# An attention and feed-forward layer on one core: masked key tiles first, an f32 lora step for the last pair, the index compared in place, and a new order of the instructions

## The chip, the cores and the metric

One core of one Trainium2 chip. The metric is the device time of one launch in microseconds. Half precision below means bf16. PE is TensorE, PEld its weight loads, DVE VectorE, ACT ScalarE, POOL GpSimd, SP the engine that issues the DMAs.

## The reference

One sequence of 2048 rows of 128 runs through an attention layer and a feed-forward layer, each with a layer norm before and after and a residual sum:

```python
x = x + _layernorm(attn(_layernorm(x)))          # 16 heads of 8, rotary positions, causal mask
x = x + _layernorm(ffn(_layernorm(x)))

# ffn
logits = x @ gate_W.T + gate_b                    # 8 experts
top1 = argmax(softmax(logits))
base = x @ wi_W.T + wi_b                          # 512 wide
for i in range(8):
    lora = (x @ lora_A[i].T) @ lora_B[i].T        # rank 4
    expert_out = relu(base + lora) @ wo_W.T + wo_b
    out = out + (top1 == i) * expert_out
```

Each row thus uses one expert's lora term. The kernel computes the 32 lora inputs of a row (8 experts, rank 4) together with the gate, and sets those of all other experts to zero, so that one product with the whole lora table gives the chosen expert's term.

## The kernel before

The 2048 rows are 16 tiles of 128, taken as 8 pairs of tiles (256 queries). A pair p needs the keys of pairs 0 to p. The heads form 4 groups of 4. A *round* is one pair of query tiles, one group and one pair of key tiles; `ROUNDS` lists them, for each p, for each group, for k from 0 to p. The round with k == p holds the diagonal and is masked, and is the last of its group.

Each round has two score tiles (letter S, L645: four bf16 matmuls with 64 rows each, two heads side by side in the array), two exponentials on ScalarE (X, L370, from one of three PSUM buffers into one of eight buffers `probs`), on masked rounds two selects on GpSimd (M, L739), and one value step (V, L664: f32 matmuls with 18 output columns, four heads side by side, that add up in `mixed`). The second key tile of a masked round needs only half of the queries. After the last round of two groups VectorE evacuates their half of `mixed` (L1183).

Ahead of it stands, for each pair, the preparation: layer norm and projection (letters 0, 1 for the first two pairs, F for the others: transposes L405, q and k L414, values L422), rotation and splitting of q and k into bf16 parts (G, on VectorE and ScalarE), and four transposes of the parts (T, L439), whose results VectorE and ScalarE copy to `qa` and `ka`. Before the scores of each pair, TensorE and VectorE read a flag that says whether the exponentials of this pair are safe without a row maximum (B); it is there when the pair's last copies are.

Behind it stands the output step of each pair (E): division, output projection, norm, gate, choice of the expert, hidden layer, second norm. For the pairs 0 to 6 it is woven into the rounds of later pairs. For pair 7 it is `tail_pe` and `tail_dve` (L527, L902), run alone, with warming matmuls (`warm`, L514, whose results nobody reads) in TensorE's waiting times. At the start `warm_head` (letter W) issues four of these after each of nine named steps of VectorE's preparation of pair 0.

The lora product splits both factors into three bf16 parts of which two sets are multiplied, 96 rows high: `select` (L1007) chooses the expert, masks the lora inputs into `um` and makes the parts in `us`; TensorE transposes them, VectorE copies them to `umT`, and two bf16 matmuls per 128 columns of the hidden layer add to what the hidden layer's f32 matmuls left in PSUM. An f32 matmul is two instructions in the trace, an f32 transpose one.

What runs when is written out: `ORDER` has one string for each engine, and each letter runs the next step of that chain. An engine runs its instructions in this order and waits in it. The expert's index is cast to f32 (`best`) and compared with 0 to 7 (`experts`):

```python
done(v.tensor_copy(best[:, :], idx[:, :, 0]))
after("best")
done(v.tensor_tensor(hot[:, :, :], experts[:, :].unsqueeze(1).to_broadcast([P, 2, E]),
                     best[:, :].unsqueeze(2).to_broadcast([P, 2, E]), ALU.is_equal))
```

## Time and profile before

| | us |
|---|---|
| median of 3 runs | 359.65 (358.42 to 359.72) |
| profiled execution | 359.6 |
| its span, first to last instruction | 357.8 |

| engine | busy us | share of the span |
|---|---|---|
| TensorE matmul | 327.5 | 92% |
| TensorE weight load | 188.1 | 53% |
| VectorE | 224.1 | 63% |
| ScalarE | 281.9 | 79% |
| GpSimd | 68.4 | 19% |

The mean granted clock of TensorE is 0.989 of full speed. A matmul's busy time holds its passage through the array too, so a row of one matmul is longer than its share in a stream of them: a stream is read from the time of many. Idle time of an engine that bounds nothing costs nothing.

### The profile page before, as it was taken

The numbers are of one execution on the slowest core, as the hardware profiler recorded it, in microseconds if no ns is written. First come the engines' busy times: TensorE is split into PE (matmuls) and PEld (weight loads), VectorE is DVE, ScalarE is ACT, GpSimd is POOL, SyncE is SP. The second block draws the span as 40 slices with busy tenths as digits, with TensorE's granted clock in tenths as the row PEclk, the third lists the DMA queues.
The fourth block names the chain that finished last, engine by engine and source line by source line (L and its number), as shares of the span: only waits on it lengthen the run. The fifth ranks groups of instructions, "written<-read, shape, count | busy, mean of one in ns | idle before, by whom it ended". The sixth has DMA issues, their size and how long they took to land.

```text
span 357.8 us, 10397 instructions
## 1 busy us (share of the span) xinstructions
PE 327.5 (92%) x4309; PEld 188.1 (53%) x4309; DVE 224.1 (63%) x780; ACT 281.9 (79%) x329; POOL 68.4 (19%) x115
## 2 busy tenths in 40 slices
PE   5787598899999899999999999999999999999883
PEld 3465354444565455554565555565556556556452
DVE  5888887987885684755367868446325434633463
ACT  1219779999878798989979889999899998998200
POOL 7101522224121130122102200102202202110210
PEclk9999879999999999999999999999999999999999
DMA  7200000000000000000000000000000000000000
GB/s 204 76 3 0 3 2 3 4 2 3 2 2 16 4 2 2 3 16 4 3 14 3 4 3 2 2 2 18 2 3 16 4 2 0 17 2 2 17 0 16
DMA packets 4262, 4.30 MB, mean 12 GB/s; under 512 B 784, under 2 KB 3216, under 8 KB 4208
## 3 DMA queue, kind: packets, MB, share of 16 engines
q1 hardware_dynamic: 4208, 3.55, 3.5%
q8 instruction: 37, 0.61, 0.7%
q14 instruction: 17, 0.14, 0.1%
HBM read 2.50 MB, written 1.05 MB: 10 GB/s over the span
## 4 chain that ended last, share of the span: by engine, by line
PE 63%; DVE 10%; issue 5%; ACT 2%; POOL 1%; DVEq 1%; POOLq 0%; ACTq 0%
PE mixed L664 29%; PE scores L645 15%; PE bench L508 4%; PE bench L499 4%; PE bench L439 2%; ACT probs L370 2%; PE bench L501 2%; PE bench L473 1%; PE bench L483 1%; PE bench L414 1%; PE bench L462 1%; PE bench L468 1%; PE bench L478 1%; DVE st L1044 1%; PE bench L489 1%
## 5 line engine op out<-in xcount | busy, mean ns | idle before, releaser
L370 ACT ACTIVATE probs<-scores 128x1024 f32<-128x1024 f32 (+1 forms) x288 | 258.6, 986 | 28.3 <-PE scores L645 25.3
L664 PE MATMUL mixed<-probs,va 128*18 128x256 f32 (+1 forms) x2304 | 138.5, 371 | 0.8 <-POOL probs L739 0.3
L645 PE MATMUL scores<-qa,ka 64*128 64x256 bf16 (+1 forms) x1152 | 84.2, 267 | 5.4 <-issue 3.8
L664 PEld LDWEIGHTS mixed<-probs,va 128*18 128x18 f32 x2304 | 57.6, 97 | 56.2 <-issue 15.5
L739 POOL TENSOR_SCALAR_AFFINE_SELECT probs<-probs 128x512 f32<-128x512 f32 x64 | 42.0, 672 | 162.7 <-ACT probs L370 162.6
L645 PEld LDWEIGHTS scores<-qa,ka 64*128 64x128 bf16 x1152 | 43.0, 94 | 45.6 <-issue 20.3
L697 POOL TENSOR_TENSOR rs<-ve,half 128x2 f32<-128x2 f32 x21 | 15.0, 715 | 96.4 <-DVE ve L1049 96.4
L1105 DVE TENSOR_SCALAR hid<-bench,wib_s 128x256 f32<-128x256 f32 x28 | 12.2, 478 | 23.5 <-PE bench L501 23.5
L439 PE MATMUL bench<-ident_b,parts 128*128 128x128 bf16 x224 | 17.4, 220 | 3.1 <-DVE qa L898 1.0
L517 PE MATMUL mixed<-rm_rows,ident_b 128*128 128x256 bf16 x92 | 15.8, 331 | 3.4 <-POOL future L714 2.4
L499 PE MATMUL bench<-hT,wi_s 128*128 128x256 f32 x56 | 18.1, 405 | 0.0
L439 PEld LDWEIGHTS bench<-ident_b,parts 128*128 128x128 bf16 x224 | 12.6, 98 | 10.4 <-issue 2.7
L508 PE MATMUL bench<-wff_s,hid 128*128 128x128 f32 x112 | 14.4, 281 | 0.0
L517 PEld LDWEIGHTS mixed<-rm_rows,ident_b 128*128 128x128 bf16 x92 | 10.1, 119 | 7.8 <-POOL future L714 2.4
L508 PEld LDWEIGHTS bench<-wff_s,hid 128*128 128x128 f32 x112 | 13.0, 191 | 2.1 <-issue 1.3
L414 PE MATMUL bench<-wqkv_s,xnT 128*128 128x256 f32 x28 | 10.7, 519 | 3.1 <-DVE xnT L779 3.1
L1110 DVE TENSOR_TENSOR fb<-bench,bias_s 128x256 f32<-128x256 f32 x7 | 3.0, 424 | 16.8 <-PE bench L508 16.8
L338 ACT CAST parts<-qk 128x512 bf16<-128x512 f32 x4 | 2.5, 621 | 11.9 <-DVE qk L826 11.9
L501 PE MATMUL bench<-umT,lora_s 96*128 96x256 bf16 x56 | 10.7, 272 | 0.0
L898 DVE COPY qa<-bench 128x1024 bf16<-128x1024 bf16 x14 | 9.6, 686 | 1.6 <-PE bench L439 1.3
L499 PEld LDWEIGHTS bench<-hT,wi_s 128*128 128x128 f32 x56 | 8.4, 189 | 3.4 <-issue 2.1
L1183 DVE COPY oa<-mixed 128x256 f32<-128x256 f32 x16 | 6.7, 420 | 4.4 <-PE mixed L664 4.4
(184 smaller groups left out, 338.8 us busy)
## 6 DMA issues: line engine op xcount, KB each, us to landing
...
oa<-lora_b SPq DMA_DIRECT2D x3, 64.0 KB, 4.0
y<-out_s SPq DMA_DIRECT2D x2, 64.0 KB, 1.6
```

The costliest lines, as they stand in the source:

```text
L370: act.activation(probs[n % NB][:, :, 0:used], scores[n % RING][:, :, 0:used], ACT.Exp, scale=SCALE)\
L414: mm = pe.matmul(m[:, 2 * D * t:2 * D * (t + 1)], xnT[:, t * P:(t + 1) * P], wqkv_s[:, 0:2 * D], start=True, stop=True)
L439: mm = pe.transpose(m[:, pair * P:(pair + 1) * P], parts[:, which, hd:hd + 2, :, :].rearrange("p h s d -> p (h s d)"), ident_b[:, :])
L499: pe.matmul(half_bank, wi_s[:, hidden], hT[:, :], start=True, stop=False)
L501: mm = pe.matmul(half_bank, lora_s[:, k, hidden], umT[:, k, :], start=False, stop=k == 1)
L508: mm = pe.matmul(m[:, t * P:(t + 1) * P], hid[:, f, t * P:(t + 1) * P], wff_s[:, f, :], start=(f == 0), stop=(f == FC - 1))
L517: nc.tensor.matmul(m[:, 0:2 * P], ident_b[:, :], rm_rows[:, :, :, :, :].rearrange("p a b c d -> p (a b c d)") [:, 0:2 * P], start=True, st ...
L645: mm = pe.matmul(scores[n % RING][:, bank, col:col + w], ka[lo:lo + HR, pair, kt * P:(kt + 1) * P], qa[lo:lo + HR, pair, q:q + w], start=T ...
L664: mm = pe.matmul(mixed[r.bank][32 * hd:32 * hd + GV, r.q_from[j]:r.q_from[j] + w], va[:, kt, r.g, hd, :], probs[n % NB][:, bank, col:col + w],
L697: pool.tensor_tensor(rs2[:, n, :], ve[:, n, :], half[:, :].to_broadcast([P, 2]), ALU.pow)\
L739: pool.affine_select(out=v, in_=v, compare_op=ALU.is_ge, fill=0.0, base=0, pattern=[[0, 2], [0, 2], [1, P]], channel_multiplier=-1).then_i ...
L1105: done(v.tensor_scalar(hid[:, f, :], bench[0][:, 2 * P * (f % 2):2 * P * (f % 2 + 1)], wib_s[:, f:f + 1], 0.0, ALU.add, ALU.max))
```

## The change

In each group the masked round comes first: k = 0 now takes the key tiles of the pair itself, the others follow from key tile 0 on; the masks on GpSimd and the wait of the values for them go by `masked` in place of `last`. In the tail the lora product is f32: VectorE writes the masked lora inputs four times side by side (`uq`), one f32 transpose for each tile puts the four copies on four groups of 32 partitions, and one f32 matmul of 32 rows for each 128 hidden columns reads its own group; the table lies four times in `oa`, loaded by four DMAs behind the store of pair 2. One semaphore count (`hid`) follows all four. The last product runs f = 0 and 1 for both tiles, then f = 2 and 3 for the first tile, then for the second. The choice of the expert compares the integer index without the cast, in all pairs. The start has 16 letters W in place of 9, four matmuls each, after other steps. `ORDER` is another one for all four engines (of the strings, the first lines stand below).

```diff
--- before.py
+++ after.py
@@ -56,15 +56,17 @@
 class Round:
 
 
+
     def __init__(self, n, p, g, k):
         self.n, self.p, self.g = n, p, g
         self.q0 = 2 * p
-        self.first, self.last = k == 0, k == p
+        self.first, self.last, self.masked = k == 0, k == p, k == 0
         self.opens = self.first and g == 0
 
         self.bank, self.begins, self.ends = g // 2, self.first and g % 2 == 0, self.last and g % 2 == 1
+        k = k - 1 if k else p
         self.kts = (2 * k, 2 * k + 1)
-        self.q_from = (0, P if self.last else 0)
+        self.q_from = (0, P if self.masked else 0)
 
     def width(self, j):
         return 2 * P - self.q_from[j]
@@ -81,7 +83,7 @@
             ROUNDS.append(Round(len(ROUNDS), _p, _g, _k))
 NR = len(ROUNDS)
 ROUND0 = [next(r.n for r in ROUNDS if r.p == p) for p in range(NP)]
-MASKED = [2 * sum(r.last for r in ROUNDS[:n + 1]) for n in range(NR)]
+MASKED = [2 * sum(r.masked for r in ROUNDS[:n + 1]) for n in range(NR)]
 
 
 KB = BANK // P
@@ -104,23 +106,24 @@
 
 ORDER = {
     "PE":
-        "00011FFWWTWWW1TTTFBSSWWWSTSWTSSTSVVTSBSSSFVSFVSSSTVVFSSSTSVVSTSVSTSSVFBFSSVSSTVSTVTVSSSESVESSVSS"
-        "TSSVESSVSFSVSSVSVSSBESSSEVVVSSSEVESSSVVSSSEVSSSEEVVSSSEVVSSSFVFSSVFSSSTVSSTVSTVTVSSSEBSSSEVVSSTS"
...
+        "0WW10011FWWWWTTTTWWFWWWWWWWWFBSSTTSSSTVSSVTSBSSSFVVSSTVVSSSFSVSSFVSTSSSTVVTVSFBSSSFSSVTVSSTVSESS"
+        "VSSEVESSVTSSSVFSSTVVFSSSVSSFBSSSVVSSTSVTSSSVVEVSESSSVVVESSSESSVESSSVEESSSVVESSVVFSSSTVSTVSSEBSSS"
...
     "DVE":
-        "N010N0GG10FGGF1GGGGTFGG1FBGTGGGTBFVGFGFVNGFGTVFGGTBFGGFGVTLEEGTGEVBEGFFEEEEVEGGEGEGENEEVFFFGTGTT"
...
+        "N010N10GG0F1GGGGFGG1TFGGFGBTGGGTVFGGBFVGGFNFVTGGFTBGFGFVGTGEEGELFVFTGFGGBFETVETEEEENEGEGVEGEEGFT"
...
     "ACT":
-        "GGGTTTGGGXXTXXXXXTGGXXXXXGXTXXXXXXXTXXGGXXXGXTXXXTXXXXXXXXXXXXXXXXXXXXXXXGXXXXXXXXXXXXXXXXXXXXXX"
...
+        "GGGTGTTGGTXXXXXTXXGGXXXXGXTXXXXXXXXXXTXGGXXXXGXTXXXXXXXXXXTXXXXXXXXXXXXXXXXXXGXXXXXXXXXXXXXXXXXX"
...
         "XXXXXXXXXXXXXXXXXXXXXXXXX",
     "POOL":
-        "NMMMMMMMMMMNMMMMMMMMMMEMMEMMMMMEMMMMMNEEMMMMEMMEMEMMMEMMEEMMMMMMEMMEEMMMEMEEMMEMMEEMMEMM",
+        "NMMMMMMMMMMMMMNMMMMMMMMMEMMMMEMMMMENMMMMEEMMMMEMMEEMMEMMMMEMMEMMMEMEEMMMMEEMEMMMEMMEEMME",
 }
 
 
@@ -188,7 +191,10 @@
         ab, a, x2 = sb("ab", [P, 2, D]), sb("a", [P, 2, D]), sb("x2", [P, 2, D])
         h, hT = sb("h", [P, 2, D]), sb("hT", [P, 2 * P])
         lg, top, idx = sb("lg", [P, 2, E + E * R]), sb("top", [P, 2, 8]), sb("idx", [P, 2, 8], U32)
-        best, hot = sb("best", [P, 2]), sb("hot", [P, 2, E])
+        hot = sb("hot", [P, 2, E])
+
+
+        uq, uqT, lora_q = y[:, :, :], xnT_[:, 0, :], oa[:, 0, 0:F]
         um, urest = sb("um", [P, 2, E * R]), sb("urest", [P, 2, E * R])
         us = sb("us", [P, 2, 2, P], BF16)
         umT = sb("umT", [3 * E * R, 2, 2 * P], BF16)
@@ -228,7 +234,7 @@
         rm_dve, rm_pe = sem("rm_dve"), sem("rm_pe")
         lora_set = sem("lora_set")
         LORA = 7
-        stored = sem("stored")
+        stored, lora_in = sem("stored"), sem("lora_in")
         fd = [Steps(sem(f"f_dve{n}"), "xa xb xnT qkb v") for n in range(2)]
         fp = [Steps(sem(f"f_pe{n}"), "xnT qkb v") for n in range(2)]
         gd = Steps(sem("g_dve"), "rc rs qk prod rest own part2 k3 q3 s room floor room2 inverse norms u most kmax "
@@ -238,17 +244,17 @@
         turned = Steps(sem("turned"), "0 1 2 3")
         out_act, out_dve = sem("rows_out_act"), sem("rows_out_dve")
         ed = Steps(sem("e_dve"), "rec y yT ab sa0 sb0 ma0 mb0 ve0 aa ab_ x2 sa1 sb1 ma1 mb1 ve1 "
-                                 "ha hb hT lg ta tb ia ib best hot um u1 ur u2 u3 umT h0 h1 h2 h3 fb "
+                                 "ha hb hT lg ta tb ia ib hot um u1 ur u2 u3 umT h0 h1 h2 h3 fb "
                                  "sa2 sb2 ma2 mb2 ve2 fa fb_ out")
         ep = Steps(sem("e_pool"), "r0 r1 r2")
         et = Steps(sem("e_pe"), "o yT attn hT gate umT h1 h3 f")
 
         td = Steps(sem("t_dve"), "rec y yT aba sta abb stb ma0 mb0 ve0 aa ab_ x2 sa1 sb1 ma1 mb1 ve1 ha hb hTb lga lgb "
-                                 "ta tb ia ib best hot um u1 ur u2 u3 umT h0 h1 fba sta2 fbb stb2 ma2 mb2 ve2 fa fb_ "
+                                 "ta tb ia ib hot um umT h0 h1 fba sta2 fbb stb2 ma2 mb2 ve2 fa fb_ "
                                  "outa outb")
         ta = Steps(sem("t_act"), "hTa h2 h3")
         tg = Steps(sem("t_pool"), "r0 r1 r2")
-        tp = Steps(sem("t_pe"), "o yT attna attnb hTa hTb gatea gateb umT h1 h3 fa fb")
+        tp = Steps(sem("t_pe"), "o yT attna attnb hTa hTb gatea gateb umT hid fa fb")
 
         block = ctx.enter_context(nc.Block())
 
@@ -321,6 +327,9 @@
             for j in range(NP - 1):
                 sp.wait_ge(ed.sem, ed.at(j, "out"))
                 sp.dma_start(out[2 * j:2 * j + 2].rearrange("t p d -> p t d"), out_s[:, :, :]).then_inc(stored, 16)
+                if j == 2:
+                    for k in range(4):
+                        sp.dma_start(lora_q[E * R * k:E * R * (k + 1), :], lora_b).then_inc(lora_in, 16)
             for t in range(2):
                 sp.wait_ge(td.sem, td.at(0, ("outa", "outb")[t]))
                 sp.dma_start(out[NT - 2 + t], out_s[:, t, :]).then_inc(stored, 16)
@@ -375,7 +384,7 @@
 
             act.wait_ge(tp.sem, tp.at(0, "hTa"))
             act.copy(hT[:, 0:P], score_banks[0][:, 0:P]).then_inc(ta.sem, 1)
-            act.wait_ge(tp.sem, tp.at(0, "h3"))
+            act.wait_ge(tp.sem, tp.at(0, "hid"))
             for f in (2, 3):
                 act.activation(hid[:, f, :], hidden_banks[f][:, 0:2 * P], ACT.Relu,
                                bias=wib_s[:, f:f + 1]).then_inc(ta.sem, 1)
@@ -519,10 +528,11 @@
 
         def warm_head():
 
-            for name in "rc rs qk prod rest part2 kmax c0 red".split():
-                nc.tensor.wait_ge(gd.sem, gd.at(0, name))
-                warm(4, mixed[0])
-                yield
+            for steps, names in ((fd[0], "xb xnT qkb"), (gd, "rc rs qk prod rest own part2 floor inverse u turn c3 row")):
+                for name in names.split():
+                    nc.tensor.wait_ge(steps.sem, steps.at(0, name))
+                    warm(4, mixed[0])
+                    yield
 
         def tail_pe():
 
@@ -565,32 +575,29 @@
             halves = [m[:, 0:2 * P] for m in hidden_banks]
             for f in range(FC):
                 pe.matmul(halves[f], wi_s[:, hidden[f]], hT[:, :], start=True, stop=False)
-            for name in ("hot", "u1", "ur"):
-                after(name)
-                warm(2, s3)
-            after("u3")
-            for k in range(2):
-                for t in range(2):
-                    mm = pe.transpose(s0.bitcast(BF16)[:, (2 * k + t) * P:(2 * k + t + 1) * P], us[:, t, k, :],
-                                      ident_b[:, :])
+            after("hot")
+            warm(2, s3)
+            after("um")
+            for t in range(2):
+                mm = pe.transpose(s0[:, t * P:(t + 1) * P], uq[:, t, :], ident[:, :])
             done(mm)
             warm(3, s3)
             after("umT")
+            pe.wait_ge(lora_in, 4 * 16)
             for f in range(FC):
-                for k in range(2):
-                    mm = pe.matmul(halves[f], lora_s[:, k, hidden[f]], umT[:, k, :], start=False, stop=k == 1)
-                if f % 2:
+                rows = slice(E * R * f, E * R * (f + 1))
+                mm = pe.matmul(halves[f], lora_q[rows, hidden[f]], uqT[rows, :], start=False, stop=True)
+            done(mm)
+            outs = (s1, s2)
+            for f, t in ((0, 0), (0, 1), (1, 0), (1, 1), (2, 0), (3, 0), (2, 1), (3, 1)):
+                if f < 2 and t == 0:
+                    after(f"h{f}")
+                elif t == 0:
+                    pe.wait_ge(ta.sem, ta.at(0, f"h{f}"))
+                mm = pe.matmul(outs[t][:, 0:P], hid[:, f, t * P:(t + 1) * P], wff_s[:, f, :],
+                               start=(f == 0), stop=(f == FC - 1), skip_group_check=True)
+                if f == FC - 1:
                     done(mm)
-            for f in range(FC):
-                if f < 2:
-                    after(f"h{f}")
-                else:
-                    pe.wait_ge(ta.sem, ta.at(0, f"h{f}"))
-                for t, m in enumerate((s1, s2)):
-                    mm = pe.matmul(m[:, 0:P], hid[:, f, t * P:(t + 1) * P], wff_s[:, f, :],
-                                   start=(f == 0), stop=(f == FC - 1), skip_group_check=True)
-                    if f == FC - 1:
-                        done(mm)
 
         def row_max_pe(pe, p):
             q0, tiles = 2 * p, 2
@@ -651,7 +658,7 @@
             def all_values():
                 for r in ROUNDS:
                     pe.wait_ge(probs_ready, 2 * r.n + 2)
-                    if r.last:
+                    if r.masked:
                         pe.wait_ge(masked, MASKED[r.n])
                     if r.opens:
                         pe.wait_ge(fd[r.p % 2].sem, fd[r.p % 2].at(r.p // 2, "v"))
@@ -733,7 +740,7 @@
             def masks():
                 for n in range(2 * NR):
                     r, w = ROUNDS[n // 2], ROUNDS[n // 2].width(n % 2)
-                    if r.last:
+                    if r.masked:
                         pool.wait_ge(probs_ready, n + 1)
                         v = probs[n % NB][:, :, 0:2 * w].rearrange("p b (k s) -> p b k s", s=w)[:, :, :, 0:P]
                         pool.affine_select(out=v, in_=v, compare_op=ALU.is_ge, fill=0.0, base=0,
@@ -957,11 +964,17 @@
             done(v.max(top[:, 0, :], lg[:, 0, 0:E]))
             after("lgb")
             done(v.max(top[:, 1, :], lg[:, 1, 0:E]))
-            select(done, after)
+            choose(done, after)
+            after("hot")
+            for t in range(2):
+                ins = v.tensor_tensor(uq[:, t, :].rearrange("p (q e r) -> p q e r", q=4, r=R),
+                                      lg[:, t, E:E + E * R].rearrange("p (e r) -> p e r", r=R).unsqueeze(1)
+                                      .to_broadcast([P, 4, E, R]),
+                                      hot[:, t, :].unsqueeze(1).unsqueeze(3).to_broadcast([P, 4, E, R]), ALU.mult)
+            done(ins)
             from_pe("umT")
-            done(v.tensor_copy(umT[:, :, :],
-                               s0.bitcast(BF16)[0:3 * E * R, 0:4 * P].rearrange("p (k t) -> p k t", k=2)))
-            from_pe("h1")
+            done(v.tensor_copy(uqT, s0[:, 0:2 * P]))
+            from_pe("hid")
             for f in range(2):
                 done(v.tensor_scalar(hid[:, f, :], hidden_banks[f][:, 0:2 * P], wib_s[:, f:f + 1], 0.0,
                                      ALU.add, ALU.max))
@@ -1004,17 +1017,20 @@
             return (heads, rec[:, :, :].rearrange("p t (c o h) -> p (t c) o h", c=2, o=2),
                     y[:, :, :].rearrange("p t (c o h d) -> p (t c) o h d", c=2, o=2, d=HD))
 
-        def select(done, after):
+        def choose(done, after):
 
             v = nc.vector
             for t in range(2):
                 after(("ta", "tb")[t])
                 done(v.max_index(idx[:, t, :], top[:, t, :], lg[:, t, 0:E]))
             after("ib")
-            done(v.tensor_copy(best[:, :], idx[:, :, 0]))
-            after("best")
             done(v.tensor_tensor(hot[:, :, :], experts[:, :].unsqueeze(1).to_broadcast([P, 2, E]),
-                                 best[:, :].unsqueeze(2).to_broadcast([P, 2, E]), ALU.is_equal))
+                                 idx[:, :, 0:1].to_broadcast([P, 2, E]), ALU.is_equal))
+
+        def select(done, after):
+
+            v = nc.vector
+            choose(done, after)
             after("hot")
             done(v.tensor_tensor(um[:, :, :].rearrange("p t (e r) -> p t e r", r=R),
                                  lg[:, :, E:E + E * R].rearrange("p t (e r) -> p t e r", r=R),
```

## Rows read from the trace of the kernel before

**Rows 1.** Windows: stretch, its length, busy us of PE, PEld, DVE, ACT, POOL, clock

```profile
50.00:85.00 35.00, 32.28 (x478) 17.23 (x476) 30.44 (x98) 34.09 (x43) 9.41 (x14) 1.00 0.01 3
85.00:330.00 245.00, 240.22 (x3382) 135.55 (x3380) 141.02 (x506) 220.62 (x245) 40.08 (x60) 1.00 0.02 5
```

**Rows 2.** Windows of 2 us around the fall of the clock, same columns

```profile
42.00:44.00 2.00, 1.05 (x10) 0.54 (x12) 0.78 (x3) 2.00 (x5) 0.01 (x1) 0.62 0.02 4
44.00:46.00 2.00, 2.00 (x18) 0.75 (x22) 2.00 (x5) 2.00 (x3) 0.62 (x1) 0.50 0.00 0
46.00:48.00 2.00, 2.00 (x19) 1.22 (x12) 1.85 (x5) 1.68 (x4) 1.08 (x2) 0.50 0.00 0
48.00:50.00 2.00, 2.00 (x23) 0.77 (x23) 0.71 (x2) 0.18 (x1) 0.37 (x1) 0.68 0.00 0
```

**Rows 3.** Timeline of TensorE at the start: start, us, engine, line, operation, count

```profile
10.35 2.05 PE L414 MATMUL bench<-wqkv_s,xnT 128*128 128x256 f32 x4 [0.61 <-DVE xnT L779]
...
21.30 1.91 PE L517 MATMUL mixed<-rm_rows,ident_b 128*128 128x256 bf16 x8
23.00 1.06 PE L439 MATMUL scores<-ident_b,parts 128*128 128x128 bf16 x8
```

**Rows 4.** Timeline of TensorE and ScalarE, pair 1's first scores and after

```profile
42.95 1.63 PE L645 MATMUL scores<-qa,ka 64*128 64x256 bf16 x12 [2.13 <-issue]
...
46.87 2.07 PE L414 MATMUL bench<-wqkv_s,xnT 128*128 128x256 f32 x4
...
50.27 1.02 ACT L370 ACTIVATE probs<-scores 128x1024 f32<-128x1024 f32 x1 [2.09 <-PE scores L645]
...
50.59 0.62 PE L439 MATMUL bench<-ident_b,parts 128*128 128x128 bf16 x8
```

**Rows 5.** Timeline of the tail, from the index to the last products

```profile
346.46 0.17 DVE L1014 CAST best<-idx 128x2 f32<-128x2 uint32 x1
346.67 0.17 DVE L1016 TENSOR_TENSOR hot<-experts,best 128x16 f32<-128x16 f32 x1
...
348.23 0.40 PE L574 MATMUL scores<-ident_b,us 128*128 128x128 bf16 x4
...
349.14 0.39 PE L581 MATMUL bench<-umT,lora_s 96*128 96x256 bf16 x2 [0.19 <-DVE umT L962]
...
349.79 0.48 DVE L966 TENSOR_SCALAR hid<-bench,wib_s 128x256 f32<-128x256 f32 x1 [0.71 <-PE scores L581]
...
350.33 1.86 PEld L590 LDWEIGHTS scores<-wff_s,hid 128*128 128x128 f32 x16 [0.42 <-DVE hid L966]
```

**Rows 6.** Timeline of the tail, the rows nearest to the new steps

```profile
336.71 0.49 DVE L932 TENSOR_TENSOR y_s<-scores,rec 128x128 f32<-128x128 f32 x2
...
337.25 0.44 PE L547 MATMUL scores<-ident,y_s 128*128 128x128 f32 x2 [0.64 <-DVE y_s L932]
...
346.05 1.03 PE L567 MATMUL scores<-hT,wi_s 128*128 128x256 f32 x4
```

**Rows 7.** Groups by line and shape, TensorE: busy us, mean ns

```profile
L567 PE MATMUL scores<-hT,wi_s 128*128 128x256 f32 x4 | 1.0, 379 | 0.0
```

**Rows 8.** Timeline, the end of the attention

```profile
330.54 3.65 PE L664 MATMUL mixed<-probs,va 128*18 128x256 f32 x64
...
331.72 1.51 ACT L370 ACTIVATE probs<-scores 128x1024 f32<-128x1024 f32 x2 [0.38 <-PE mixed L664]
...
334.46 0.85 PE L664 MATMUL mixed<-probs,va 128*18 128x256 f32 x16 [0.28 <-POOL probs L739]
```

**Rows 9.** Page, DMA issues: count, KB each, us from issue to landing

```profile
oa<-lora_b SPq DMA_DIRECT2D x3, 64.0 KB, 4.0
```

**Rows 10.** Timeline of VectorE at the start

```profile
15.24 0.42 DVE L779 COPY xnT<-scores 128x256 f32<-128x256 f32 x1
...
27.02 0.69 DVE L898 COPY qa<-scores 128x1024 bf16<-128x1024 bf16 x1 [0.83 <-PE scores L439]
...
29.95 0.69 DVE L839 TENSOR_TENSOR rest<-qk,parts 128x512 f32<-128x512 f32 x1 [1.30 <-ACT parts L338]
```

More of the change, by code:

```diff
@@ L112 @@
-        "SSEVSSEVSSSVVESSSESSVVSSSESSVEESSSVVSSSEVSSEVESSVVSSSVVSSVSSEVESSSVSSVVESSSESSVSESSSVEESSSVVVVV",
+        "0WW10011FWWWWTTTTWWFWWWWWWWWFBSSTTSSSTVSSVTSBSSSFVVSSTVVSSSFSVSSFVSTSSSTVVTVSFBSSSFSSVTVSSTVSESS"
+        "VSSEVESSVTSSSVFSSTVVFSSSVSSFBSSSVVSSTSVTSSSVVEVSESSSVVVESSSESSVESSSVEESSSVVESSVVFSSSTVSTVSSEBSSS"
+        "VESSVTSSSVVSTVSSSTVESSSEVVTSSSVVESSSEVSSSEVSSSEESSVVSSSEVVESSSEVVSSSVVSSBFSSSVVESSSEVSSVVESSSEVS"
+        "EVSSSEESSSFSVSESSVVVSSSEVVSESSSFVTSSSVFVSSSFVSSFSVSSTVSSTVVTSSSVVVSSSBTSSVSSEVESSSVVSVESSSEVSSSE"
@@ L113 @@
+        "VSSSEESSVVSSSEVVESSSEVTSSVSSVVSSSVESSVESVSSSVVESSSEVSSSESSVEESSSTVSTVSSSEVVESSSEBSVSSVSVSSVSSEVV"
+        "SSSEVVSSSVVESSSESSVSSESSVVSSSVVSSEESSSVSESVVSSESSVVSSESSVVSSVSSVVSSVESSSEVSSSVVVESSSESVSSESSVEES"
+        "SSVVVV",
     "DVE":
-        "N010N0GG10FGGF1GGGGTFGG1FBGTGGGTBFVGFGFVNGFGTVFGGTBFGGFGVTLEEGTGEVBEGFFEEEEVEGGEGEGENEEVFFFGTGTT"
-        "TBGEGEVTETEFTEEETEEGGEVEEEEEBEFEVEEEEEEEFGEEGGEGEFVTFETFGFGFETGTBEGGGEVTETTEEGEGEEEEEVTEEEEEEEEB"
-        "EEEEVEEEEEEEEEEEEEVEEEEEEEEEEEV",
+        "N010N10GG0F1GGGGFGG1TFGGFGBTGGGTVFGGBFVGGFNFVTGGFTBGFGFVGTGEEGELFVFTGFGGBFETVETEEEENEGEGVEGEEGFT"
@@ L121 @@
+        "XXXXXXXXXXXXXXXXXXXXXXXXXXXXXXGXXXXXXXXXXXXXXXXXXXXXXXXXXXXXXXXXXXXXXXXGXXXXXXXXXXXXXXXXXXXXXXXX"
+        "XXXXXXXXGXXXXXXXXXXXXXXXXXXXXXXXXXXXXXXXXXXXXXXXXXXXXXXXXXXXXXXXXXXXXXXXXXXXXXXXXXXXXXXXXXXXXXXX"
         "XXXXXXXXXXXXXXXXXXXXXXXXX",
     "POOL":
-        "NMMMMMMMMMMNMMMMMMMMMMEMMEMMMMMEMMMMMNEEMMMMEMMEMEMMMEMMEEMMMMMMEMMEEMMMEMEEMMEMMEEMMEMM",
+        "NMMMMMMMMMMMMMNMMMMMMMMMEMMMMEMMMMENMMMMEEMMMMEMMEEMMEMMMMEMMEMMMEMEEMMMMEEMEMMMEMMEEMME",
 }
```

7 lines of the change are left out of this document (2 added, 5 removed).

## The prediction

> **What bounds the kernel now.** I read the busy shares by stretch first. From 85 to 330 us TensorE is busy 240.22 of 245 us and ScalarE 220.62; from 50 to 85 it is the other way round, ScalarE 34.09 of 35 and TensorE 32.28 [rows 1]. So three regimes follow one another: a start, in which pair after pair of query tiles is prepared by a chain through VectorE, ScalarE and TensorE; a stretch bound by ScalarE's exponentials; and the long rest, bound by TensorE. After that comes a tail for the last pair alone, in which each engine waits for the one before it.
>
> In the long rest the work of TensorE decides. I counted the runs of equal letters in its order: 352 before, 350 after, and the scores, values, transposes and feed-forward steps are the same in number. Nothing is saved there unless a stall goes, and of 245 us only 4.78 are idle [rows 1]. So I look for the change at the two ends.
>
> The granted clock is the second view. It is 0.62, 0.50, 0.50 and 0.68 in the four stretches from 42 to 50 us [rows 2], where TensorE had little to do just before, while it waited for the last tiles of pair 1. That is 2 x (0.38 + 0.50 + 0.50 + 0.32) = 3.4 us of full-clock work lost. The matmuls' own rows show the lower level (1.2 GHz) earlier too: four matmuls for q and k take 2.05 us at 10.35 and 2.07 at 46.87, and eight warming matmuls 1.91 us at 21.30 [rows 3, 4].
>
> **The change, part by part.**
>
> *The tail.* (a) The cast of the index goes: 346.46 to 346.67, -0.21 [rows 5]. The comparison then reads an integer; between 0 and one more operation of its size (+0.17), and I take 0, since the cast itself is no dearer than the comparison. (b) From the start of the comparison to the transposes it now takes 348.23 - 346.67 = 1.56 us [rows 5]. After, the comparison (0.21 to its successor) is followed by two products of 128 elements; the two 128x128 products of the same line at 336.71 took 0.49 [rows 6]; with 0.05 to TensorE 0.75, so -0.81. (c) Two f32 transposes took 0.44 and the four bf16 ones 0.40 [rows 5, 6]: +0.04. The copy behind them has 256 f32 in place of 512 bf16; nothing in the rows speaks for a difference, 0. (d) The eight bf16 lora matmuls, of which four must be done before VectorE starts, hold it 349.79 - 349.14 = 0.65 us [rows 5]. After, four f32 calls, each two instructions with a weight load of its own, must all be done. No row shows f32 in four row groups. If weight loads set the pace, as in the last product (16 in 1.86, 0.116 each [rows 5]), the last starts after 7 x 0.116 = 0.81, and with 0.38 for itself (the 256 columns of the hidden layer [rows 7]) and 0.04 to VectorE it is 1.23: +0.58. From below, values in four column groups: 64 f32 matmuls in 3.65 us, 0.057 each [rows 8], makes 0.82, +0.17. From above, one after the other as in the hidden layer (four in 1.03, so (1.03 - 0.38) / 3 = 0.217 [rows 6]), makes 1.94, +1.29. I take +0.58, as these loads have the 128 f32 columns of the rows at 350.33; the 18 columns of the values are further off. (e) The sums in another order let VectorE begin two instructions earlier: 2 x 0.116 = -0.23. The second tile's sum is then ready when VectorE has done with the first, so nothing takes this back. In all -0.21 - 0.81 + 0.04 + 0.58 - 0.23 = -0.63, between -1.05 and +0.25.
>
> Where values show four groups side by side, the Trainium skill (TensorE: Matmul & The Clock Gate, "Measured speedup vs the span model") goes further: it has four tiles of 32 rows take hardly longer than one, with 3.07 times the speed measured. No run so far shows it for f32 with row groups; by the estimate from that page of the Trainium skill the tail would be over half a microsecond shorter than with my term.
>
> *Masked tiles first.* The last round of all now has no mask. Before, values of four rounds end at 330.54 + 3.65 = 334.19, but the last round waits for GpSimd's two selects until 334.46 [rows 8], so 0.27 goes. It doesn't get shorter than that: the last exponentials end at 331.72 + 1.51 = 333.23, and the unmasked round's second one takes 1.02 [rows 4] where the masked took about half, so they end near 333.75, still inside the values that TensorE has to do. The masked tiles' saved columns only change place. I take -0.25, from -0.3 to +0.5, the latter if the four trailing rounds in place of five leave TensorE waiting for the last exponential. Inside the order each masked round waits for GpSimd at the start of its group rather than at its end; the order puts other rounds between, so 0. The bank that opens there waits for its evacuation beside this.
>
> *The index comparison in the other seven pairs* is one short VectorE operation less in a stretch where VectorE is busy 141.02 of 245 us [rows 1]: 0. *Four more DMAs* stand on SP's queue behind the store of pair 2; a 64 KB load of this table lands in 4.0 us [rows 9], and the next store and the tail come far later: 0.
>
> *The new order at the start.* Against it: eight warming matmuls and pair 1's transposes are now issued ahead of pair 0's q and k. At the lower clock that is 8 x 0.24 = 1.9 plus some 0.4, of which 0.61 fills idle time before 10.35 [rows 3]; pair 0 comes about 1.5 us later. For it: VectorE's waits of 0.83 and 1.30 at 27.02 and 29.95 [rows 10] go, as it does pair 1's step meanwhile and ScalarE makes pair 1's first copy before pair 0's last rows; and pair 1's copy of 0.42 at 15.24 moves into the wait for q and k [rows 10]. That is 2.55 against 1.5, near 1.0 us earlier at pair 1's first scores, now 42.95 [rows 4], if ScalarE keeps up; I take half, -0.5. Then the q and k matmuls of pair 3 (2.07 us at 46.87) stand ahead of scores, and ScalarE waits 2.09 us until 50.27 [rows 4]. In the new order eight score tiles come before them. TensorE must still do them, later and beside ScalarE's busy stretch; of the 2.09 I take a third, -0.7. What is next late there is ScalarE. Sum -1.2. The ends are those of the two rivals on the clock, below. Of the 64 warming matmuls (36 before) none stands behind the first scores any more, where 16 stood.
>
> *Sum.* The profiled execution took 359.6 us, its span 357.8; the median of the runs is 359.65, as good as the same. 359.6 - 0.63 - 0.25 - 1.2 = 357.5.
>
> **The rivals.**
>
> *The lower clock goes altogether* (faster). The order after pair 1's first scores is denser, and if the clock isn't lowered there, the 3.4 us come back except for the 0.7 counted and some that ScalarE's bound swallows: about 2 more, 355.5. Against it: TensorE's idle time before those scores, 2.13 us [rows 4], remains, and the warming matmuls before it go.
>
> *The lower clock comes sooner* (slower). Without the 16 warming matmuls between pair 0's scores, the clock could fall before pair 1's transposes. These follow each other through ScalarE and VectorE, eight transposes taking 1.06 at the lower clock [rows 3] and 0.62 at the higher [rows 4]: 4 x 0.44 = 1.8. With the 1.5 us of pair 0 then uncovered: 359.6 - 0.88 + 1.8 + 1.5 = 362.0. It decides if the granted clock is at a half before pair 1's first transposes; a fall only after its last ones costs no more than now.
>
> *The lora calls run one after the other*: +1.29 for +0.58, so 358.2. *They run side by side*, as the values in column groups do: +0.17, so 357.1. This second is the rule of the Trainium skill named above (TensorE: Matmul & The Clock Gate), which no run so far shows for row groups.
>
> *The new order gives nothing at the start*, because ScalarE's stretch from 50 to 85 us absorbs what comes earlier, or new stalls give it back: 359.6 - 0.88 = 358.7.
>
> **How the numbers follow.** Forecast 0.28 (its own range 356.8 to 358.3), clock kept 0.20, clock lost sooner 0.13, lora in sequence 0.12, lora side by side 0.10, no gain at the start 0.17. Half a percent, 1.8 us, is about what a measurement of this kernel can tell from no change, so faster means below 357.85. To it go two thirds of the forecast, the clock kept and most of lora side by side: 0.45. Slower is the earlier fall of the clock and a little besides: 0.15. The rest, 0.40, is no difference. The range from 354.9 to 360.2 leaves out the slower case and the best of the clock case.
>
> **What would show it.** Tail: from the comparison to the first hidden row on VectorE 0.21 + 0.49 + 0.05 + 0.48 + 0.47 + 1.23, some 2.9 us, where it now takes 349.79 - 346.67 = 3.1 [rows 5]; the lora matmuls' spacing, 0.06, 0.12 or 0.22 us, tells which price holds. End of attention: no select between the last exponential and the last values. Start: pair 0's first scores some 1.5 us later, pair 1's near 42.5; ScalarE without a wait of 2 us near 50; the granted clock from 30 to 50 us decides between forecast and rivals. The forecast is wrong if pair 1's scores come after 44 us, or if the long stretch has more idle time than 5 us.

## The result

The kernel after takes 357.14 us (median of 7 runs, 355.63 to 358.12) where the one before took 359.51 (median of 7 runs, 358.05 to 359.72): 0.9939 of the time, with a 95% interval of 0.9909 to 0.9968. That ratio is 2.2 us or 0.6% faster. The profiled execution of after took 358.08 us, its span 356.4; it is one of the longer ones of its runs, so the profiles show a difference of 1.4 us (357.8 to 356.4) and the medians one of 2.4.

Where the 1.4 us of the spans lie can be read from VectorE's 16 evacuations of finished value sums (two for each pair). They are milestones: all values up to there are done. The 4th, the 8th and the last cut both spans into four pieces. Timeline of VectorE, before and then after:

```profile
68.69 0.42 DVE L1183 COPY oa<-mixed 128x256 f32<-128x256 f32 x1
...
128.06 0.42 DVE L1183 COPY oa<-mixed 128x256 f32<-128x256 f32 x1
...
335.37 0.42 DVE L1183 COPY oa<-mixed 128x256 f32<-128x256 f32 x1 [2.13 <-PE mixed L664]
```

```profile
67.12 0.43 DVE L1199 COPY oa<-mixed 128x256 f32<-128x256 f32 x1 [1.40 <-PE mixed L671]
...
127.67 0.42 DVE L1199 COPY oa<-mixed 128x256 f32<-128x256 f32 x1
...
334.71 0.42 DVE L1199 COPY oa<-mixed 128x256 f32<-128x256 f32 x1 [1.13 <-PE mixed L671]
```

| piece | before | after | change | predicted |
|---|---|---|---|---|
| start to 4th evacuation | 68.69 | 67.12 | -1.57 | -1.2 |
| 4th to 8th | 59.37 | 60.55 | +1.18 | 0 |
| 8th to last | 207.31 | 207.04 | -0.27 | -0.25 |
| last to the end of the span | 22.43 | 21.69 | -0.74 | -0.63 |

Two rows of the table came as predicted, the start came better, and the new loss is in a stretch to which the prediction gave nothing. The first two rows are those of one execution each, and executions differ there: tail_only (below), whose start is that of before, has its 4th evacuation at 67.23 and its 8th at 126.63, 1.46 and 1.43 us ahead of before. So what the new order is worth is read further down from many runs (order_only), not from these two rows.

**The start.** Timeline of TensorE and ScalarE of after:

```profile
9.59 1.92 PE L526 MATMUL mixed<-rm_rows,ident_b 128*128 128x256 bf16 x8
...
11.73 1.16 PE L423 MATMUL bench<-wqkv_s,xnT 128*128 128x256 f32 x4
...
30.65 0.51 PE L652 MATMUL scores<-qa,ka 64*128 64x256 bf16 x8 [1.17 <-issue]
...
32.84 1.03 PE L448 MATMUL bench<-ident_b,parts 128*128 128x128 bf16 x8 [1.10 <-ACT ka L368]
...
34.99 1.03 PE L448 MATMUL bench<-ident_b,parts 128*128 128x128 bf16 x8
...
37.94 0.62 PE L448 MATMUL bench<-ident_b,parts 128*128 128x128 bf16 x8
...
42.29 0.51 PE L652 MATMUL scores<-qa,ka 64*128 64x256 bf16 x8 [3.51 <-issue]
...
47.07 1.02 ACT L379 ACTIVATE probs<-scores 128x1024 f32<-128x1024 f32 x1 [1.00 <-PE scores L652]
```

Pair 0's q and k take 1.16 us here, where they took 2.05 at 10.35 before [rows 3]. VectorE reads them at 13.00 for 12.51 before, 0.49 us later and not 1.5, and by pair 0's first scores this is made up (30.65 for 30.71). The eight warming matmuls ahead of q and k are neither enough for the 1.16 nor needed for it: order_only has them too and takes 1.91; masks_first, with the start of before, takes 1.10 without them. Timeline of TensorE, order_only and then masks_first (both described below):

```profile
11.37 1.91 PE L420 MATMUL bench<-wqkv_s,xnT 128*128 128x256 f32 x4
```

```profile
10.13 1.10 PE L400 MATMUL bench<-wqkv_s,xnT 128*128 128x256 f32 x4 [0.61 <-DVE xnT L765]
```

When the clock rises there differs from execution to execution. Pair 0's first scores start at 29.46 to 31.05 us in the five traces with the start of after (after_again, order_only, lora_one_group and last_masked_late besides itself), and at 28.18 to 30.71 in the four with the start of before (before_warm, tail_only and masks_first besides itself). The trace of before is the latest of its four, so the profiled pair can't tell how much later pair 0 comes.

Pair 1's first scores stand at 42.29 (before 42.95 [rows 4]). ScalarE's wait near 50 us is halved, 1.00 for 2.09. Between the two pairs' first scores the transposes at 32.84 and 34.99 take 1.03 for 0.62: the granted clock was 0.62 from 32 to 34 us and 0.53 from 34 to 36.

**The clock and the long stretch.** Windows of after, columns as in [rows 1]:

```profile
42.00:44.00 2.00, 1.29 (x13) 0.74 (x14) 1.97 (x5) 2.00 (x5) 0.77 (x1) 0.68 0.00 0
44.00:46.00 2.00, 2.00 (x22) 0.88 (x25) 1.91 (x4) 2.00 (x5) 1.41 (x2) 0.50 0.05 12
46.00:48.00 2.00, 2.00 (x40) 1.19 (x36) 1.12 (x5) 1.00 (x3) 0.00 (x0) 0.97 0.00 0
...
62.00:64.00 2.00, 1.57 (x8) 1.03 (x8) 1.97 (x5) 2.00 (x4) 0.65 (x2) 0.80 0.04 8
64.00:66.00 2.00, 2.00 (x18) 0.73 (x20) 1.73 (x4) 2.00 (x4) 0.76 (x1) 0.50 0.00 0
66.00:68.00 2.00, 1.90 (x32) 0.90 (x28) 0.81 (x4) 0.57 (x2) 0.00 (x0) 0.85 0.00 0
...
85.00:330.00 245.00, 241.11 (x3389) 134.71 (x3386) 137.16 (x499) 221.79 (x246) 42.38 (x61) 1.00 0.02 7
```

The granted clock falls at 42 to 48 us, where 2 x (0.32 + 0.50 + 0.03) = 1.7 us of full-clock work are lost for the 3.4 before, and now again at 62 to 68, for 2 x (0.20 + 0.50 + 0.15) = 1.7. From 85 to 330 us TensorE idles 3.89 us where it idled 4.78 [rows 1].

The +1.18 lies between the 4th and the 8th evacuation. Windows of that piece, before and then after:

```profile
68.69:128.06 59.37, 56.58 (x810) 31.40 (x807) 45.94 (x154) 52.46 (x61) 14.01 (x20) 1.00 0.02 5
```

```profile
67.12:127.67 60.55, 57.59 (x824) 32.25 (x824) 47.35 (x160) 52.66 (x60) 15.20 (x20) 1.00 0.02 4
```

TensorE idles 2.79 us there before and 2.96 after, so 0.17 of the +1.18 is idle time and 1.01 is work. TensorE's groups by line show the work: count, then busy us and mean ns, then idle time ahead. Before and then after:

```profile
L645 PE MATMUL scores<-qa,ka 64*128 64x256 bf16 (+1 forms) x224 | 16.4, 264 | 1.1 <-ACT probs L370 0.9
L439 PE MATMUL bench<-ident_b,parts 128*128 128x128 bf16 x62 | 4.8, 220 | 0.4 <-DVE ka L898 0.4
```

```profile
L652 PE MATMUL scores<-qa,ka 64*128 64x256 bf16 (+1 forms) x228 | 17.0, 264 | 1.7 <-ACT probs L379 1.5
L448 PE MATMUL bench<-ident_b,parts 128*128 128x128 bf16 x72 | 5.6, 220 | 0.9 <-DVE va L800 0.9
```

The new order does ten more of the preparation's transposes here (+0.8 us) and four more score matmuls (+0.6). By the order it is one step T, eight transposes, and one step S more; the other two transposes fall on this side because VectorE evacuates the 4th only at 68.69 before, 0.61 us after the last values end at 68.08. The same groups from the start to the 4th evacuation show where the transposes came from, 77 before and 67 after:

```profile
L439 PE MATMUL bench<-ident_b,parts 128*128 128x128 bf16 x77 | 6.0, 220 | 2.3 <-DVE qa L898 1.0 <-ACT ka L359 0.9 <-DVE qkb L787 0.3
```

```profile
L448 PE MATMUL bench<-ident_b,parts 128*128 128x128 bf16 x67 | 6.1, 241 | 1.1 <-ACT ka L368 1.1
```

By this count half of the lead of 1.57 us at the 4th evacuation was work put off, not work saved.

**The tail.** Timeline of after, from the comparison on:

```profile
345.80 0.17 DVE L1027 TENSOR_TENSOR hot<-experts,idx 128x16 f32<-128x16 f32 x1
346.01 0.49 DVE L970 TENSOR_TENSOR y_s<-lg,hot 128x128 f32<-128x128 f32 x2
...
346.25 0.59 PE L577 MATMUL mixed<-hT,wi_s 128*128 128x256 f32 x2
...
346.68 0.38 PE L526 MATMUL scores<-rm_rows,ident_b 128*128 128x256 bf16 x2
...
346.90 0.38 PE L582 MATMUL scores<-ident,y_s 128*128 128x128 f32 x2
...
347.32 0.42 DVE L976 COPY xnT<-scores 128x256 f32<-128x256 f32 x1 [0.82 <-PE scores L582]
...
347.80 0.48 PE L589 MATMUL bench<-xnT,oa 32*128 32x256 f32 x1 [0.19 <-DVE xnT L976]
...
347.80 0.48 PE L589 MATMUL scores<-xnT,oa 32*128 32x256 f32 x2
...
347.82 0.48 PE L589 MATMUL mixed<-xnT,oa 32*128 32x256 f32 x1
...
348.12 0.37 PE L589 MATMUL bench<-xnT,oa 32*128 32x256 f32 x1
...
348.58 0.48 DVE L979 TENSOR_SCALAR hid<-bench,wib_s 128x256 f32<-128x256 f32 x1 [0.84 <-PE mixed L589]
...
350.76 0.29 DVE L983 TENSOR_TENSOR fb<-scores,bias_s 128x128 f32<-128x128 f32 x1 [1.30 <-PE scores L597]
```

The comparison follows the index without a cast. The products end at 346.50, but their transposes start at 346.90: on TensorE, whose instructions go in order, the hidden layer's last part (346.25) and two warming matmuls (346.68) stand ahead. Four first halves of the lora calls start within 0.02 us of each other, and the step takes 348.58 - 347.80 = 0.78 us. From the first hidden row to the first sum it is 2.18. Before it was 352.20 - 349.79 [rows 5] = 2.41:

```profile
352.20 0.29 DVE L970 TENSOR_TENSOR fb<-scores,bias_s 128x128 f32<-128x128 f32 x1 [1.53 <-PE scores L590]
```

### The profile page after: what moved, and what is told of

It reads as the page before. It is cut to its first block, busy times and chain, and to the rows that moved or that the text cites. A ratio compares the mean times of both kernels' runs of the same rounds, so it can differ in the third digit from the quotient of the medians.

```text
span 356.4 us, 10428 instructions
## 1 busy us (share of the span) xinstructions
PE 326.4 (92%) x4331; PEld 188.5 (53%) x4331; DVE 220.4 (62%) x769; ACT 282.3 (79%) x329; POOL 70.1 (20%) x115
## 4 chain that ended last, share of the span: by engine, by line
PE 72%; DVE 14%; issue 6%; ACT 6%; DMA 1%; POOL 1%; DVEq 0%; POOLq 0%; ACTq 0%
PE mixed L671 33%; PE scores L652 18%; ACT probs L379 4%; PE bench L508 4%; PE bench L517 4%; PE bench L448 3%; PE bench L510 2%; PE bench L423 2%; PE bench L492 1%; PE bench L482 1%; PE bench L471 1%; DVE xn L782 1%; DVE rs L826 1%; DVE rc L822 1%; DMA xs<-x 1%
## 5 line engine op out<-in xcount | busy, mean ns | idle before, releaser
L652 PE MATMUL scores<-qa,ka 64*128 64x256 bf16 (+1 forms) x1152 | 85.8, 269 | 9.9 <-issue 5.3
L746 POOL TENSOR_SCALAR_AFFINE_SELECT probs<-probs 128x512 f32<-128x512 f32 x64 | 43.3, 694 | 165.7 <-ACT probs L379 165.6
L526 PE MATMUL mixed<-rm_rows,ident_b 128*128 128x256 bf16 x120 | 18.3, 311 | 3.4 <-POOL future L721 2.4
L448 PE MATMUL bench<-ident_b,parts 128*128 128x128 bf16 x224 | 18.2, 226 | 2.4 <-ACT ka L368 1.1
L526 PEld LDWEIGHTS mixed<-rm_rows,ident_b 128*128 128x128 bf16 x120 | 12.6, 110 | 7.5 <-POOL future L721 2.4
L1116 DVE COPY umT<-bench 96x512 bf16<-96x512 bf16 x7 | 2.9, 421 | 12.2 <-PE bench L498 12.2
```

The source lines that it names most:

```text
L448: mm = pe.transpose(m[:, pair * P:(pair + 1) * P], parts[:, which, hd:hd + 2, :, :].rearrange("p h s d -> p (h s d)"), ident_b[:, :])
L526: nc.tensor.matmul(m[:, 0:2 * P], ident_b[:, :], rm_rows[:, :, :, :, :].rearrange("p a b c d -> p (a b c d)") [:, 0:2 * P], start=True, st ...
L652: mm = pe.matmul(scores[n % RING][:, bank, col:col + w], ka[lo:lo + HR, pair, kt * P:(kt + 1) * P], qa[lo:lo + HR, pair, q:q + w], start=T ...
L746: pool.affine_select(out=v, in_=v, compare_op=ALU.is_ge, fill=0.0, base=0, pattern=[[0, 2], [0, 2], [1, P]], channel_multiplier=-1).then_i ...
```

## The experiments

All ratios are to the kernel before on the same chip, with 95% intervals.

**The change in halves.** tail_only is the old order (its warming matmuls too) and the old place of the masks with the new last pair and the uncopied index; order_only is after with the old last pair.

```diff
 tail_only, against after
-        self.first, self.last, self.masked = k == 0, k == p, k == 0
+        self.first, self.last = k == 0, k == p
...
-        k = k - 1 if k else p
...
     "PE":
-        "0WW10011FWWWWTTTTWWFWWWWWWWWFBSSTTSSSTVSSVTSBSSSFVVSSTVVSSSFSVSSFVSTSSSTVVTVSFBSSSFSSVTVSSTVSESS"
+        "00011FFWWTWWW1TTTFBSSWWWSTSWTSSTSVVTSBSSSFVSFVSSSTVVFSSSTSVVSTSVSTSSVFBFSSVSSTVSTVTVSSSESVESSVSS"
...
```

> The kernel before with the new last pair alone (f32 lora in four row groups, sums in the other order, index uncopied everywhere), old order and masks last. Theory, the parts add up: from the end of the last values to the last instruction it took 22.49 us before and 21.76 after, so about -0.7 of 359.5: 358.8. Rival, the tail's gain is noise and all of it came from the order: 359.5, tail again near 22.5 us.

```diff
 order_only, against after
-                rows = slice(E * R * f, E * R * (f + 1))
-                mm = pe.matmul(halves[f], lora_q[rows, hidden[f]], uqT[rows, :], start=False, stop=True)
-            done(mm)
+                for k in range(2):
+                    mm = pe.matmul(halves[f], lora_s[:, k, hidden[f]], umT[:, k, :], start=False, stop=k == 1)
+                if f % 2:
+                    done(mm)
...
```

> The changed kernel with the old last pair (bf16 lora in parts, old order of the sums), but the new order, masked tiles first and the index uncopied. Theory, the parts add up: 357.1 + 0.7 = 357.8, that is 1.7 us under the kernel before, with pair 1's first scores near 42.3 us. Rival, the start gives nothing: 359.2, only the select at the end of the attention and the cast saved.

tail_only: 358.01 us for 359.51, 0.9967 (0.995 to 0.9985). order_only: 357.5 for 359.51, 0.9949 (0.992 to 0.9978). Both halves gain, and their product 0.9916, which counts the cast twice, lies within the interval of the whole. From the last evacuation to the end it is 355.6 - 333.92 = 21.68 us in tail_only, as in after, and 355.3 - 333.09 = 22.21 in order_only, which has only the cast of the new tail.

order_only is 1.8 us faster than before (0.8 to 2.9 by its interval). Without some 0.2 for the cast and 0.3 for the end of the attention, about 1.3 us are left for the new order at the start. In its profile the 4th evacuation stands at 65.23, 3.46 us earlier than before, and the stretch to the 8th takes 60.82: +1.45 on the old order, of the same kind as in after.

**The warming matmuls.** no_head_warm leaves out the 64 warming matmuls of the letters W but keeps their waits; they make nothing of the result.

```diff
                     nc.tensor.wait_ge(steps.sem, steps.at(0, name))
-                    warm(4, mixed[0])
                     yield
```

> The changed kernel whose 16 letters W keep their waits but issue no warming matmul (64 fewer; they are no part of what is computed). Theory, they hold up the clock where the preparation runs through TensorE: without them the q, k matmuls and the transposes of pairs 0 and 1 run at 1.2 GHz, some 2 to 4 us more until pair 1's first scores: 358.5 to 361. Rival, they only fill time in which TensorE waits for VectorE: 357.1 within 0.5, first scores of pair 1 near 42.

It is no slower but takes 356.04 us, 0.9919 (0.9887 to 0.995). Its granted clock is 0.50 from 28 to 36 us, so the trigger of the rival "the lower clock comes sooner" is there in full, and pair 1's first scores come at 41.66 all the same, before those of after at 42.29. This early fall doesn't delay them.

warm_between goes the other way, with 40 more: 8 ahead of pair 0's scores, 8 between its transposes, 24 in the wait for pair 1's last tiles.

```diff
-        "0WW10011FWWWWTTTTWWFWWWWWWWWFBSSTTSSSTVSSVTSBSSSFVVSSTVVSSSFSVSSFVSTSSSTVVTVSFBSSSFSSVTVSSTVSESS"
+        "0WW10011FWWWWTTTTWWFWWWWWWWWFwwBSSTwwTSSSTVSSVTSwwwwwwBSSSFVVSSTVVSSSFSVSSFVSTSSSTVVTVSFBSSSFSSVTVSSTVSESS"
...
+            for n in range(10):
+                if n < 4:
+                    warm(4, mixed[1])
+                else:
+                    nc.tensor.wait_ge(probs_ready, 6)
+                    warm(4, score_banks[4])
+                yield
```

> The changed kernel with 40 more warming matmuls in TensorE's idle time: 8 ahead of pair 0's first scores, 8 between its transposes, 24 while it waits for pair 1's flag. Theory, the falls of the granted clock at 32 to 36 and 43 to 46 us cost what they take from TensorE: clock 1.00 from 30 to 50 us, 1 to 2 us less, 355.1 to 356.1. Rival, ScalarE's stretch bounds there: clock 1.00 and no gain, 357.1 within 0.5, or the added matmuls delay the transposes: 357.6.

355.68 us, 0.9899 (0.9874 to 0.9925). The granted clock is 1.00 from 16 us on, pair 1's first scores come at 42.12, and the 4th evacuation stands at 64.46. That is 67.12 - 64.46 = 2.66 us ahead of after. no_head_warm, whose clock is low earlier but 1.00 from 40 us, has its 4th at 63.89.

The traces of nine runs with the new order, those of the runs below among them, agree on what a fall costs. Time from pair 1's first scores to the 4th evacuation, by the falls of the granted clock in it:

| falls after 40 us | runs | us |
|---|---|---|
| none | no_head_warm, warm_between, warm_and_tail, warm_and_tail_again | 22.23 to 22.36 |
| one, near 42 | order_only, lora_one_group, last_masked_late | 23.53 to 23.58 |
| two, near 42 and 62 | after, after_again | 24.83 to 24.91 |

Each fall takes about 1.7 us of full-clock work and costs 1.2 to 1.3 us of time. The falls before 36 us leave no mark: no_head_warm has one and warm_between has none. The second fall costs 1.0 us up to the 8th evacuation (85.38 and 85.46 us from pair 1's first scores, for 84.37 to 84.40).

before_warm puts the same 24 warming matmuls into the kernel before, in its wait for pair 1's tiles.

```diff
-        "00011FFWWTWWW1TTTFBSSWWWSTSWTSSTSVVTSBSSSFVSFVSSSTVVFSSSTSVVSTSVSTSSVFBFSSVSSTVSTVTVSSSESVESSVSS"
+        "00011FFWWTWWW1TTTFBSSWWWSTSWTSSTSVVTSwwwwwwBSSSFVSFVSSSTVVFSSSTSVVSTSVSTSSVFBFSSVSSTVSTVTVSSSESVESSVSS"
...
+                nc.tensor.wait_ge(probs_ready, 6)
+                warm(4, score_banks[4])
```

> The kernel before with 24 warming matmuls more, in TensorE's wait of 2.1 us for pair 1's flag, and nothing else. Theory, the fall of the granted clock behind this wait is a loss of its own: clock 1.00 from 40 to 50 us, ScalarE's wait of 2.09 us near 50 gone or halved, 1.5 to 2.5 us less: 357.0 to 358.0. Rival, ScalarE's stretch swallows it: clock 1.00 and 359.5 within 0.5.

358.51 us for 358.77, 0.9986 (0.9969 to 1.0003), although its clock is 1.00 from 36 us. The 3.4 us of full-clock work that the prediction read from [rows 2] are worth at most 0.3% there, 1.1 us. The 4th evacuation comes 0.86 us earlier (67.83 for 68.69), less than the 1.46 by which tail_only differs with the same start. ScalarE, busy 34.09 of the 35 us that follow [rows 1], fits as the one that swallows them; no run shows it.

**The last pair.** lora_one_group puts the four lora calls into one row group; it uses the same 32 rows for all four, which leaves the arithmetic as it was.

```diff
-                rows = slice(E * R * f, E * R * (f + 1))
+                rows = slice(0, E * R)
```

> The changed kernel whose four f32 lora calls all read the first group of 32 partitions, which holds the same copy. Theory, groups side by side are what made the step short (0.78 us to VectorE): in one group the eight instructions follow each other by 0.21 us, 1.9 us to VectorE, 1.1 us more in the tail. Rival, the step is short for another reason, such as quick weight loads of 32 rows: 0.8 us again, or 1.2 if the loads set the pace.

Timeline of lora_one_group (one execution):

```profile
347.00 0.69 PE L589 MATMUL bench<-xnT,oa 32*128 32x256 f32 x2 [0.19 <-DVE xnT L976]
347.54 1.02 PE L589 MATMUL scores<-xnT,oa 32*128 32x256 f32 x4
348.40 0.59 PE L589 MATMUL mixed<-xnT,oa 32*128 32x256 f32 x2
...
349.03 0.48 DVE L979 TENSOR_SCALAR hid<-bench,wib_s 128x256 f32<-128x256 f32 x1 [2.08 <-PE mixed L589]
```

The step takes 349.03 - 347.00 = 2.03 us instead of 0.78: one after the other the calls cost about what the upper bound of the prediction said (1.94). Four row groups are 2.6 times as fast. The execution took 359.4 us; the clock fell in its tail too (0.62 from 350 to 352 us, the last product 2.98 us for 2.05), so its total says nothing of the step.

warm_and_tail is warm_between with the cover of the tail's transposes taken away: the last quarter of the hidden layer's product goes behind them, and the five warming matmuls around them go.

```diff
-            for f in range(FC):
+            for f in range(FC - 1):
                 pe.matmul(halves[f], wi_s[:, hidden[f]], hT[:, :], start=True, stop=False)
-            after("hot")
-            warm(2, s3)
             after("um")
...
-            warm(3, s3)
+            pe.matmul(halves[FC - 1], wi_s[:, hidden[FC - 1]], hT[:, :], start=True, stop=False)
```

> The kernel of the run warm_between whose tail issues the last quarter of the hidden layer's product behind the two f32 transposes and drops the five warming matmuls around them. Theory, since the tail's transposes stood 0.4 us behind that product and two warming matmuls, 0.3 to 0.4 us less from the last values to the end, 21.4 us in place of 21.76; the whole 355.3. Rival, the moved product then holds up the lora matmuls, or the clock falls: 21.8 us or more.

Timeline of warm_and_tail:

```profile
343.45 0.17 DVE L1035 TENSOR_TENSOR hot<-experts,idx 128x16 f32<-128x16 f32 x1
...
344.20 0.44 PE L590 MATMUL scores<-ident,y_s 128*128 128x128 f32 x2
...
344.48 0.60 PE L592 MATMUL mixed<-hT,wi_s 128*128 128x256 f32 x2
...
345.94 0.48 DVE L987 TENSOR_SCALAR hid<-bench,wib_s 128x256 f32<-128x256 f32 x1 [0.84 <-PE mixed L597]
```

Now comparison to transposes takes 344.20 - 343.45 = 0.75 us, the value of the prediction's step, for 1.10 in after, and the tail from the last evacuation to the end 353.7 - 332.35 = 21.35 for 21.69. 355.41 us for 358.77, 0.9917 (0.9888 to 0.9946).

**The masks.** last_masked_late is after with the mask of the very last group back in its last round; masks_first is the kernel before with nothing but the masked rounds first (GpSimd's letters sorted to fit).

```diff
 last_masked_late, against after
+        late = p == NP - 1 and g == G - 1
+        if late:
+            self.masked = k == p
...
-        k = k - 1 if k else p
+        if not late:
+            k = k - 1 if k else p
```

> The changed kernel with the mask of the last group of the last pair at its end again, as before; all other groups have it first. Theory, only this end gives the gain of masks first: the last values wait for GpSimd's two selects again, their end 0.2 to 0.3 us later against the start of the last three score tiles (4.41 us after, so 4.6 to 4.7). Rival, ScalarE's last exponentials decide and the time is the same: 4.4 us.

Timeline of last_masked_late (one execution, 356.93 us):

```profile
329.33 2.79 PE L675 MATMUL mixed<-probs,va 128*18 128x256 f32 x48
...
331.12 1.27 POOL L750 TENSOR_SCALAR_AFFINE_SELECT probs<-probs 128x512 f32<-128x512 f32 x2 [0.20 <-ACT probs L383]
...
332.54 0.85 PE L675 MATMUL mixed<-probs,va 128*18 128x256 f32 x16 [0.42 <-POOL probs L750]
```

The values end at 333.39, 4.71 us after the last score tiles start at 328.68; in after it is 334.64 - 330.23 = 4.41. The wait for the selects is back with 0.42 us and costs 0.30: the prediction's -0.25 from the other side, in one execution.

```diff
 masks_first, against before
-        self.first, self.last = k == 0, k == p
+        self.first, self.last, self.masked = k == 0, k == p, k == 0
...
+        k = k - 1 if k else p
...
-        self.q_from = (0, P if self.last else 0)
+        self.q_from = (0, P if self.masked else 0)
...
```

> The kernel before with masked tiles first and nothing else; the orders of the other engines are the old ones, GpSimd's letters are sorted anew, as its selects come earlier. From the evacuation that ends pair 1 to that which ends pair 3 it took 59.37 us before and 60.55 to 60.82 in the new order. Theory, the new order and not the place of the mask costs this: 59.4 us again, and from the end of pair 3 to the last evacuation 0.3 us less than 207.31. Rival, values wait for the selects at the start of each group: 60.5 us or more.

362.82 us for 358.73, 1.011 (1.0085 to 1.0135): slower by 4 us. Its 4th evacuation is at 67.58; to the 8th it takes 60.02 us, and from there to the last 210.56 where before took 207.31. Waits of 128 to 338 us (total us, times, longest), before and then masks_first:

```profile
ACT probs L370 <- PE scores L645: 16.4, 30, 2.2
...
PEld scores L645 <- ACT probs L370: 10.6, 30, 0.5
```

```profile
ACT probs L356 <- PE scores L631: 19.5, 29, 2.1
...
PEld scores L631 <- ACT probs L356: 13.8, 40, 0.7
```

Scores wait 3.2 us longer for exponentials to free their banks, and exponentials 3.1 us longer for scores. Which of the two begins the loss isn't shown; the values' group idles 0.2 us in this stretch, so it isn't that values wait for the selects. Put first without a new order, the masked rounds cost more than the whole change brings. The reverse, the new order with all masks last, wasn't tried.

**Both versions once more, on one chip.** after_again is after, warm_and_tail_again is warm_and_tail.

> The changed kernel as it is, beside the next one on one chip. 357.1 us, between 355.6 and 358.1 as the granted clock falls once or twice between 30 and 68 us.

> The kernel of the run warm_and_tail once more, beside the changed kernel on one chip. Theory, the clock holds from 20 us on and the tail is 0.35 us shorter: 355.4 us, 1 to 2 us under the changed kernel. Rival, the difference of the two was one of chips: within 0.5 us of it.

after 357.07 us, 0.9939 (0.9917 to 0.9962); warm_and_tail 355.24, 0.9887 (0.9862 to 0.9911). The intervals don't meet: the version with more warming and the uncovered transposes beats both kernels, by some 1.8 us the one after and 3.5 the one before.

## Why the prediction came out as it did

The total (357.5 predicted, 357.14 measured, within the range) is better than its parts. Three of its terms missed, and the two in the tail, of opposite sign, nearly cancel.

- **Cast, -0.21.** Held: from the start of the last index search to the comparison it is 0.20 us (345.60 to 345.80), before 0.40 (346.27 to 346.67).
- **Comparison to transposes, 1.56 to 0.75.** Failed: 1.10. The products took the 0.49 of the price; "with 0.05 to TensorE" was wrong. What ran on TensorE beside the old, longer chain was cover there and became the new wait, 0.35 us. warm_and_tail shows it: with the product moved behind the transposes and the warming matmuls left out the step is 0.75.
- **Lora calls, +0.58.** Failed in size: 0.78 us in place of 1.23, so +0.13. The weight loads don't set the pace, the nearest row (the same 128 columns) was the wrong neighbour, and the further one, values in four column groups, was right (+0.17). This is the rival "side by side": the four calls start within 0.02 us, and against one group the step is 2.03 / 0.78 = 2.6 times as fast. The Trainium skill (TensorE: Matmul & The Clock Gate, "Measured speedup vs the span model") has 3.07 times for four tiles of 32 rows with 512 columns; the trace agrees in kind, for f32 and 256 columns.
- **Sums in another order, -0.23.** Held: -0.23.
- **End of attention, -0.25.** Held: 0.30 the other way round in last_masked_late, one execution.
- **"Inside the order each masked round waits for GpSimd ..., so 0".** Values don't wait for the selects in masks_first either, but the first place costs 4 us with the old order; the prediction gave the masks' place no price of its own and had no row for one.
- **Start, -1.2.** The sign and the milestones held (pair 1's scores at 42.29, near 42.5; ScalarE's wait 1.00 for 2.09; VectorE's waits of 0.83 and 1.30 gone), and the 1.3 us that the ratio of order_only leaves are near the -1.2, within an interval of some 1 us on either side. "Pair 0 comes about 1.5 us later" is open: it is 0 in the profiled pair, but the trace of before is the latest of four there. The term took the level of the clock at q and k as given, and they ran at either level with both starts. "Nothing is saved there" is true of the long stretch, but more can be put into it, and this term failed: ten transposes more between 68 and 128 us take back half of what the 4th evacuation had gained. Start and stretch to the 8th together bring -0.39 in the profiled pair (128.06 to 127.67), and in order_only 128.06 - 126.05 = 2.0; the trace of after has the second fall of the clock, that of order_only doesn't.
- **The clock rivals.** Their price was wrong in both. The fall at 42 to 50 us was worth 3.4 us of TensorE's work but at most 1.1 us of time (before_warm); an early fall was to cost 3.3 us and cost none (no_head_warm). In the new order the clock is worth more: each fall after 40 us costs 1.2 to 1.3 us, and warm_between has its 4th evacuation 2.66 us earlier. The prediction didn't have a second fall at 62 us.

What stays open: where the clock falls differs from execution to execution, and no run here says why. The difference of the medians (2.4 us) exceeds that of the profiled pair (1.4) by 1.0 us, which is what the second fall in the trace of after costs up to the 8th evacuation; that this is the reason isn't shown.
